# Making the low halves of the output weights on VectorE instead of GpSimd, at four places of each head

## The diff under test

The four subtracts of each head for the output weights leave GpSimd's loop and are put into VectorE's list, the list of the first head and the list of the fifteen others. GpSimd keeps the subtracts of the projection weights. ScalarE's lists, which hold the high halves and the scaling, and TensorE's are as before. In ScalarE's list of the later heads the four chunks stand so: `("weights",0,2), ("split",0,8), ("weights",0,3), ("turn maxima",1,0), ("weights",0,4), ("split",0,9), ("weights",1,0), ("values",0,6), ("weights",1,1), ("values",0,7), ("split",0,10), ("values",0,8), ("weights",1,2), ("weights",1,3), ("split",0,11), ("turn maxima",2,0), ("weights",1,4), ("values",0,9)`. In TensorE's list the steps there are `("scores",1,2), ("scores",1,3), ("values",0,9), ("turn maxima",2,0), ("scores",1,4), ("scores",2,0), ("rough",0,6), ("weigh",0,0)`.

```diff
 # vector_order(), heads 1 to 15
-                ("weights", 0, 4), ("low values", 0, 6), ("weights", 1, 0), ("values", 0, 7), ("weights", 1, 1),
+                ("weights", 0, 4), ("split", 0, 8), ("low values", 0, 6), ("weights", 1, 0), ("values", 0, 7), ("weights", 1, 1), ("split", 0, 9),
                 ("rough", 0, 4), ("low values", 0, 7), ("values", 0, 8), ("weights", 1, 2), ("rough", 0, 5),
-                ("weights", 1, 3), ("low values", 0, 8), ("values", 0, 9), ("weights", 1, 4), ("low values", 0, 9),
-                ("rough", 0, 6), ("normalise", 0, 0), ("weights", 2, 0), ("turn outputs", 0, 0), ("weights", 2, 1),
+                ("weights", 1, 3), ("split", 0, 10), ("low values", 0, 8), ("values", 0, 9), ("weights", 1, 4), ("low values", 0, 9),
+                ("rough", 0, 6), ("normalise", 0, 0), ("weights", 2, 0), ("split", 0, 11), ("turn outputs", 0, 0), ("weights", 2, 1),
...
 # first_vector_order(), head 0
-                ("low", 0, 3), ("project", 0, 4), ("turn", 0, 0), ("low", 0, 4), ("low values", 0, 0), ("turn", 0, 1),
+                ("low", 0, 3), ("project", 0, 4), ("turn", 0, 0), ("split", 0, 8), ("low", 0, 4), ("low values", 0, 0), ("turn", 0, 1),
...
-                ("values", 0, 5), ("weights", 0, 0), ("weights", 0, 1), ("low values", 0, 4), ("rough", 0, 3),
+                ("values", 0, 5), ("weights", 0, 0), ("split", 0, 9), ("weights", 0, 1), ("low values", 0, 4), ("rough", 0, 3),
...
-                ("weights", 0, 3), ("weights", 0, 4), ("weights", 1, 0), ("low values", 0, 6), ("low values", 0, 7),
+                ("weights", 0, 3), ("weights", 0, 4), ("split", 0, 10), ("weights", 1, 0), ("low values", 0, 6), ("low values", 0, 7),
...
-                ("weights", 1, 2), ("low values", 0, 9), ("weights", 1, 3), ("rough", 0, 6), ("normalise", 0, 0),
+                ("weights", 1, 2), ("split", 0, 11), ("low values", 0, 9), ("weights", 1, 3), ("rough", 0, 6), ("normalise", 0, 0),
...
 # GpSimd
-            def split_outputs(h):
-
-                for c in range(KD, n_chunks):
-                    pool.wait_ge(w_split, SPLIT * n_chunks * h + SPLIT * c + 2)
-                    pool.tensor_tensor(wo_lo[:, c - KD, :], stage[:, c % 2, :], wo_hi[:, c - KD, :], ALU.subtract)\
-                        .then_inc(w_split, 1)
...
             with pool.Fori(0, H - 1) as h:
-                split_outputs(h)
                 split_projections(h + 1)
-            split_outputs(H - 1)
...
 # VectorE
+                def low_outputs(c):
+
+                    dve.wait_ge(w_split, SPLIT * (KD + PAIRS) * h + SPLIT * c + 2)
+                    dve.tensor_tensor(wo_lo[:, c - KD, :], stage[:, c % 2, :], wo_hi[:, c - KD, :], ALU.subtract)\
+                        .then_inc(w_split, 1)
+
                 for what, j, n in vector_order() if h else first_vector_order():
...
+                    if what == "split":
+                        low_outputs(n)
```

## What the kernel has to compute

```python
def _moe_attn(x, Wq, Wk, Wv, Wo, Wsel_v, Wsel_o):
    q = _rope(jnp.einsum('bsd,hdp->bhsp', x, Wq))
    k = _rope(jnp.einsum('bsd,hdp->bhsp', x, Wk))
    gv = _gate(x, Wsel_v)
    v = jnp.einsum('bsd,bhse,hedp->bhsp', x, gv, Wv)
    att = jax.nn.softmax(jnp.einsum('bhsp,bhtp->bhst', q, k) / np.sqrt(P), axis=-1)
    o = jnp.einsum('bhst,bhtp->bhsp', att, v)
    go = _gate(x, Wsel_o)
    return jnp.einsum('bhsp,bhse,hepd->bsd', o, go, Wo)      # H=16, EX=8, P=64, D=1024, 1250 tokens
```

## Where the time went without the edit

| what | value |
|---|---|
| time, median of 3 | 2938.77 us (2938.3 to 2944.26) |
| the profiled execution: time, span | 2939.79 us, 2938.0 us |
| TensorE busy (matmul) | 2800.2 us, 95% of the span |
| VectorE, ScalarE, GpSimd busy | 1951.0 us, 1332.8 us, 404.0 us |
| mean granted clock of TensorE | 0.989 of full speed |
| chain that ended last, by engine | PE 83%; DVE 8%; ACT 3%; issue 3%; DVEq 2% |
| GpSimd's subtracts for the output weights (L826) | 64, 136.2 us in all, 2128 ns each |
| GpSimd's subtracts for the projection weights (L819) | 120, 173.7 us in all, 1448 ns each |

### Its profile

How to read it: one execution, slowest core, us unless ns; L and a number is a source line. 1 busy time by engine, 2 the same in 40 slices (tenths; PEclk the granted TensorE clock), 3 DMA queues, 4 the chain that set the end, 5 groups by cost and what they waited for, 6 DMA issues and landing times.

```text
span 2938.0 us, 53714 instructions
## 1 busy us (share of the span) xinstructions
PE 2800.2 (95%) x20209; PEld 1610.7 (55%) x20209; DVE 1951.0 (66%) x4509; ACT 1332.8 (45%) x2609; POOL 404.0 (14%) x286
## 2 busy tenths in 40 slices
PE   4888988999999999999999999999999999999998
PEld 2444555555555555555555555555555555555544
DVE  7786786666666657575757575757575757575775
ACT  3343454535353535353535353535353536262554
POOL 1001012111110101010101010101020202020340
PEclk9998999999999999999999999999999999999999
DMA  4231226203030303030303030303030303030354
GB/s 134 83 83 51 85 96 117 77 20 82 20 82 20 82 20 82 20 81 20 82 18 83 16 86 15 86 15 86 15 86 15 86 15 86 15 86 15 93 103 115
DMA packets 94386, 181.66 MB, mean 62 GB/s; under 512 B 8450, under 2 KB 56118, under 8 KB 94012
## 3 DMA queue, kind: packets, MB, share of 16 engines
q1 hardware_dynamic: 46300, 121.19, 14.1%
q10 hardware_dynamic: 43664, 41.61, 6.0%
q0 software_dynamic: 4176, 15.49, 2.7%
HBM read 160.98 MB, written 22.40 MB: 62 GB/s over the span
## 4 chain that ended last, share of the span: by engine, by line
PE 83%; DVE 8%; ACT 3%; issue 3%; DVEq 2%; DMA 1%; ACTq 0%; POOL 0%; POOLq 0%
PE ps L1911 28%; PE ps L1876 27%; PE ps L1894 7%; PE ps L1980 4%; PE ps L1964 3%; PE ps L1965 3%; PE ps L1945 3%; PE ps L1786 2%; PE ps L2060 2%; DVE h_hi L978 2%; DVE h_lo L980 2%; PE ps L2038 1%; ACT pT L1553 1%; PE ps L1716 1%; DVE pT L1227 1%
## 5 line engine op out<-in xcount | busy, mean ns | idle before, releaser
L1876 PE MATMUL ps<-wo_hi,og_hi 128*128 128x512 f16 x1280 | 485.5, 379 | 2.0 <-DVE arena L1313 1.4
L1911 PE MATMUL ps<-wqkv_hi,xT_hi 128*128 128x512 f16 x1280 | 485.4, 379 | 0.0
L1911 PE MATMUL ps<-wqkv_lo,xT_hi 128*128 128x512 f16 x1280 | 485.3, 379 | 0.0
L1911 PE MATMUL ps<-wqkv_hi,xT_lo 128*128 128x512 f16 x1280 | 485.1, 379 | 0.0
L1876 PE MATMUL ps<-wo_hi,og_lo 128*128 128x512 f16 x1280 | 485.0, 379 | 0.0
L1876 PE MATMUL ps<-wo_lo,og_hi 128*128 128x512 f16 x1280 | 485.0, 379 | 0.0
L1551 ACT ACTIVATE p<-ps,consts 125x500 f32<-125x500 f32 x400 | 269.3, 673 | 278.4 <-PE ps L1965 167.3
L1227 DVE TENSOR_TENSOR pT<-p,pT 125x500 f16<-125x500 f32 x400 | 313.7, 801 | 95.3 <-ACT pT L1553 94.6
L826 POOL TENSOR_TENSOR wo_lo<-stage,wo_hi 128x1024 f16<-128x1024 f32 x64 | 136.2, 2128 | 1407.0 <-ACT stage L1586 1406.9
L1233 DVE SCALAR_TENSOR_TENSOR arena<-ps,arena 125x512 f32<-125x512 f32 x312 | 213.8, 686 | 147.3 <-PE ps L1876 147.2
L1553 ACT ACTIVATE pT<-ps,consts 125x500 f16<-125x500 f32 x400 | 269.7, 674 | 0.0
(11 more groups left out here) (271 smaller groups left out, 5021.0 us busy)
## 6 DMA issues: line engine op xcount, KB each, us to landing
go_b<-goT_dram ACTq DMA_DIRECT2D x160, 250.0 KB, 4.7
stage<-wqkv SPq DMA_DIRECT2D x120, 320.0 KB, 3.0
stage<-wo SPq DMA_DIRECT2D x64, 512.0 KB, 3.9
xb<-x SPq DMA_DIRECT2D x20, 448.0 KB
a_dram<-h_hi SPq DMA_DIRECT2D x10, 560.0 KB
h_lo<-a_dram SPq DMA_DIRECT2D x10, 560.0 KB
x_dram<-xb SPq DMA_DIRECT2D x10, 500.0 KB
x_dram<-rowvecs POOLq DMA_DIRECT2D x10, 500.0 KB, 20.5
```

Source lines behind the costliest of these rows:

```text
L1876: last = pe.matmul(ps[:, 6 + half, :], o_part_[:, j % 2, k, a, :], w_part[:, k, half * HALF:(half + 1) * HALF], start=(k == 0 and o_part_ ...
L1911: last = pe.matmul(ps[:, values_bank(h, i), :], x_part[:, k, i, :], w_part[:, k, 2 * P:WQKV], start=(k == 0 and x_part is xT_hi and w_part ...
```

## Expected

The prediction took TensorE to bound the kernel and summed 4.4 us a head over 15 heads, 66 us, with nothing net for the first head, to 3005 us, range 2966 to 3030.

## Timing with the edit

Slower: a run takes 3.0% more time than it did.

The changed kernel took 3030.88 us (median of four, 3029.53 to 3032.22) against 2941.52 us before in the same comparison: ratio 1.0304, 95% interval 1.0286 to 1.0322, so 89 us slower.

A forecast was written before the change was run, and what follows sets the result against it.

The forecast's parts named there:

- TensorE is the bound: Around one head's output-weight splits TensorE is busy 78.4 of 80 us, so a late step is paid nearly in full.
- The chain through the lists: Late low halves in VectorE's list delay ScalarE's chunks 9 and 11, then the maxima copy, by about 4.7 us.
- The 4.4 us a head: TensorE, with nothing else in its list at the late copy, loses 4.4 us a head over 15 heads, 66 us.
- The carried lag: Chunk 9's late start, behind chunk 8's subtract, carries on; about 1.9 us of it is still there at values 8.
- VectorE's price and the relief: VectorE's subtract of 1024 columns, about 1.27 us, and the end of stretching by GpSimd's 2.13 us subtracts roughly cancel.
- The other side: Lists catch up within TensorE's value products, vanished contention saves 1 us a head: 2923 us; faster by over 0.2%, chance 0.08.

## Looking back

### Why the change cost 3% and the prediction fell short of it

**The main cause.** The low half of an output-weight chunk releases the next chunk on ScalarE, and in the changed kernel it waits for its turn in VectorE's list. ScalarE stood still 139 us in 45 waits for it, three a head in 15 heads. The third wait holds the copy of the row maxima that TensorE's next scores need, which then comes 3.9 us later in the head than before (4.2 us in one head), and TensorE has nothing else in its list and sits idle. Behind that idle time its clock falls, which costs 17 of the 89 us. Shown by runs: with the same subtracts on VectorE but three of the four earlier in its list the kernel took 2957.9 instead of 3030.9 us. With VectorE doing equal work at the changed kernel's places, nothing waiting for it and GpSimd's own subtracts cut to one column, it took 2967.6 us.

**TensorE is the bound.** The prediction said that a step that comes late to TensorE is paid nearly in full. Right: it was busy 146.2 of the 147.8 us of a head before, and in a changed head with its clock at 1.00 its idle time grew by 4.35 of the 4.8 us that the head lost.

**The chain through the lists.** The prediction followed chunk 9, chunk 10's subtract, chunk 11, the copy, the scores. That path is the one that the runs show. It put chunk 9 4.8 us later; measured 4.75. It put chunk 11 3.2 us later by the place of chunk 10's subtract alone; with the subtracts of chunks 8 and 9 moved up and chunk 10's left, chunk 11 was 3.2 us late (24.90 us after chunk 8's start against 21.70) and TensorE waited 2.76 us for the copy, where 2.8 was forecast. It put the copy 4.7 us later with the lag of chunks 8 and 9; measured 3.9, since the lag left when VectorE comes to the values of tile 8 is 1.2 us (18.70 us after chunk 8's start against 17.51) and not 1.9. Moving chunks 8 and 9 alone gave 3011.9 us and moving chunk 10 as well 2957.9 us, so the larger share hangs on chunk 10.

**The 4.4 us a head.** The prediction took 4.4 us a head for TensorE's waits, and the idle time grew by 4.35. That they agree is partly luck. The idle time does not all stand at the copy: 2.5 us do (2.8 in one head), and 1.25 us come earlier, where the row maxima that stand behind chunk 9's subtract hold the next rough scores. The carried lag was put 0.7 us too high, and a wait of 0.7 us for the gated outputs, behind chunk 11's subtract, was not in the sum; the two make up for each other.

**The step that failed: a term was left out.** The prediction's sum of 66 us over 15 heads was TensorE's waiting alone and had nothing for TensorE's clock. Behind the wait for the copy the granted clock is 0.52 in a window of 3 us, the lower of its two levels (1.2 GHz of 2.4), where it was 1.00 before. This happened in 13 of the 15 heads, and there the 40 matmuls of the first weighted sum took 3.2 instead of 2.1 us in the two heads compared. A head with the fall takes 153.9 us, one without it 152.6. With dummy matmuls in the wait the clock stayed at 1.00 and the kernel took 3014.1 instead of 3030.9 us, so the term is worth 17 us. The Trainium skill has, on its page "TensorE: Matmul & The Clock Gate", section "What's actually happening", that the array's clock is passed at half or full rate according to how busy the engine has been; the runs agree, with 0.52 behind the wait and 1.00 with the wait filled. A second, smaller term was missing too: with the clock at 1.00 TensorE was still busy 0.5 us longer a head with the same matmuls, 7 us over 15 heads. The terms add up: 15 heads at 4.84 us are 73 us where 66 were forecast, and with the clock's 17 us they make 90 us, against the 89 measured. The time lies 0.9 us above the range of 2966 to 3030 us.

**VectorE's price and the relief do not cancel.** The prediction sized a subtract of 1024 columns at 1.27 us (measured 1.218) and set it off against VectorE no longer being stretched by GpSimd. That was wrong: with GpSimd's subtracts cut to one column and nothing else changed the kernel took 2942.5 us, ratio 1.0003 (0.9993 to 1.0012), so the relief is worth nothing, while the work on VectorE at those places, with nothing waiting for it, costs 27 us. Of these 27 us 16 are waits of TensorE: 10.8 us for the gated outputs, a wait that the kernel before doesn't have, and 8.8 instead of 3.3 us for the last low values. The 27 us do not simply add to the chain through the copy, since that chain hides the second of them; the first, 10.0 us over the 15 heads of the changed kernel, was missed.

**The other side.** The strongest case for a faster kernel was that the lists catch up within TensorE's value products and that the contention was worth 1 us a head. The value products do absorb a part (of 4.75 us at chunk 9, 1.2 us are left at the values of tile 8), but between chunk 10's low half and the copy there are only the values of tile 9 as cover, and the contention was worth 0.

**What stays open.** With three subtracts moved up a head still takes 148.9 us, 1.1 more than before; 0.8 us of it are idle time of TensorE, most of it the wait for the gated outputs, and 0.3 us are busy time of TensorE (146.5 against 146.2 us), whose origin was not traced, nor was that of the 0.5 us in the changed kernel. Moving chunk 11's subtract behind the gated outputs was not tried.

### What to carry to other kernels

When a step moves to another engine, follow what its semaphore releases and not only what it costs: here 1.2 us of work, off the path on GpSimd, held an engine for 1.5 to 4.6 us at a time because it stood a few steps too late in an ordered list. Put such a step right behind the point at which its operands are there, and check which buffer or chunk it hands on. When a wait of two or three microseconds appears on a TensorE that was nearly always busy, add the slower matmuls behind it to the sum; here they made up 17 of the 89 us.

### What the runs showed of the hardware

- The granted clock of TensorE fell to its lower level behind short waits between busy stretches. Behind a wait of 2.5 us (2.8 in one head) with 1.25 us of idle time some 7 us ahead of it, it fell in 13 of 15 heads; behind a wait of 2.76 us without the earlier one, in 10 of 15; behind 2.03 us with 0.99 us just ahead of it (both engines' subtracts at work at one time), in 15 of 15. Behind the longest wait that the same part of a head had before, 1.15 us, it stayed at 1.00 in all 15. In the last head it fell once behind 2.01 us (GpSimd's subtracts cut to one column) and once behind 1.24 us with 0.6 us some 3 us ahead (VectorE's added work beside that). One kernel's executions differed by 11 us as the mean clock went from 0.984 to 0.979.
- VectorE's operations with two operands in SBUF and GpSimd's subtracts took turns: a 64-column operation of 0.2 us took 2.15 us and ended within 0.1 us of GpSimd's subtract. The reductions of row maxima, which read PSUM alone, took 1.18 to 1.20 us in all 160 cases of the kernel before, 17 of them beside a GpSimd subtract. The Trainium skill, page "SBUF — State Buffer", section "SBUF: two separate sides", says that the port pair which the two engines share is held exclusively for a whole instruction; the trace agrees with its 2.15 us.
- Taking GpSimd's output-weight subtracts down to one column, and with them the most part of that contention, changed nothing in this kernel (ratio 1.0003): a stretched operation is no loss where its engine has room.
